# First layer's attention scores: two-term fp32r products against one plain fp32 product per head on half of the rows

## The edit

Queries and keys of the first layer are kept as plain fp32 tiles `q0` and `k0` of 128 rows. ScalarE alone copies the queries out of PSUM (one instruction, with the bias), VectorE alone the keys (one instruction, scaled); the low parts, the doubling of the keys and the zeros of `k_l` are gone. The scores of a head are one fp32 product per 128 queries over the 64 rows of that head, instead of two fp32r products over 128 rows. The two heads write different PSUM banks (`ps_s[:, slot, h]`), where before a bank held both heads of 128 queries. The products of a unit alternate between the heads, except in the first unit, where head 0 is done first. Row maxima, exponentials and turns follow the new placement. The core of the diff:

```diff
-        q_hl = carve("q_hl", [2, 2, B, LEN], F32R)
-        k_hh = carve("k_hh", [2, 2, B, LEN], F32R)
-        k_l = carve("k_l", [2, 2, B, LEN], F32R)
+        q0 = carve("q0", [2, B, LEN])
+        k0 = carve("k0", [2, B, LEN])
...
                 copied(f"q0_{m}")
-                pe.wait_ge(k0_doubled, m + 1)
-                for it in range(CH):
-                    for h in range(2):
-                        for t, kk in enumerate((k_hh, k_l)):
-                            mm = pe.matmul(ps_s[:, slot, it, h * LEN:(h + 1) * LEN],
-                                           q_hl[:, k, h, b, it * P:(it + 1) * P], kk[:, k, h, b, :],
-                                           start=t == 0, stop=t == 1)
-                    if n == 0 and it == 0:
+                copied(f"k0_{m}")
+                tiles = [(it, h) for it in range(CH) for h in range(2)]
+                if n == 0:
+                    tiles = [(it, h) for h in range(2) for it in range(CH)]
+                for i, (it, h) in enumerate(tiles):
+                    mm = pe.matmul(ps_s[:, slot, h, it * LEN:(it + 1) * LEN],
+                                   q0[HALF[h], k, b, it * P:(it + 1) * P], k0[HALF[h], k, b, :],
+                                   start=True, stop=True)
+                    if n == 0 and i == 1:
                         mm.then_inc(first_scores, 1)
                 mm.then_inc(scores_ready, 1)
...
-            pe.wait_ge(k_l_zeroed, 1)
             for n in range(B):
                 scores0(n)
...
-            def copy_q0(m):
-                src, k = ready(f"q0_{m}"), m % 2
-                for h in range(2):
-                    dve.wait_ge(q0_hi_ready, m * 2 + h + 1)
-                    own, other = HALF[h], HALF[1 - h]
-                    ins = low(q_hl[other, k, h].rearrange("p b l -> p (b l)"), src[own], ALU.add,
-                              col_of("r_w_bias", m)[own], q_hl[own, k, h].rearrange("p b l -> p (b l)"))
-                copied(f"q0_{m}", ins)
-
             def copy_k0(m):
 
-                src, k = ready(f"k0_{m}"), m % 2
-                for h in range(2):
-                    dve.wait_ge(k0_hi_ready, m * 2 + h + 1)
-                    own, other = HALF[h], HALF[1 - h]
-                    ins = low(k_l[own, k, h].rearrange("p b l -> p (b l)"), src[own], ALU.mult, SCALE0,
-                              k_hh[own, k, h].rearrange("p b l -> p (b l)"))
-                copied(f"k0_{m}", ins)
-                for h in range(2):
-                    own, other = HALF[h], HALF[1 - h]
-                    ins = nc.vector.tensor_copy(k_hh[other, k, h].rearrange("p b l -> p (b l)"),
-                                                k_hh[own, k, h].rearrange("p b l -> p (b l)").bitcast(F32))
-                ins.then_inc(k0_doubled, 1)
+                src = ready(f"k0_{m}")
+                copied(f"k0_{m}", nc.vector.tensor_scalar(k0[:, m % 2].rearrange("p b l -> p (b l)"), src, SCALE0, None,
+                                                          ALU.mult))
...
             def row_max0(n):
                 dve.wait_ge(scores_ready, n + 1)
-                nc.vector.tensor_reduce(negmax[:, n % 4, 0:4], ps_s[:, n % 2].rearrange("p a (h l) -> p (a h) l", h=2),
+                nc.vector.tensor_reduce(negmax[:, n % 4, 0:4], ps_s[:, n % 2].rearrange("p h (i l) -> p (h i) l", i=CH),
                                         AX.X, ALU.max, negate=True).then_inc(max_ready, 1)
...
-            dve.wait_ge(zeros_set, 1)
-            nc.vector.tensor_copy(k_l[:].rearrange("p k h b l -> p (k h) (b l)"),
-                                  zeros[:, None, :].broadcast_to([P, 4, B * LEN])).then_inc(k_l_zeroed, 1)
             for s in range(SRC):
                 split_z(s)
                 split_first(s)
             dve.wait_ge(col_loaded, 16)
-            dve.wait_ge(k_l_zeroed, 1)
-            copy_q0(0)
             copy_k0(0)
...
-                (copy_q0, copy_k0)[b](m + 2)
+                if b == 1:
+                    copy_k0(m + 2)
...
             def copy_q0(m):
                 src = ready(f"q0_{m}")
-                for h in range(2):
-                    own = HALF[h]
-                    nc.scalar.activation(q_hl[own, m % 2, h].rearrange("p b l -> p (b l)"), src[own],
-                                         ACT.Identity, bias=col_of("r_w_bias", m)[own], scale=1.0).then_inc(q0_hi_ready, 1)
-
-            def copy_k0(m):
-                src = ready(f"k0_{m}")
-                for h in range(2):
-                    own = HALF[h]
-                    nc.scalar.activation(k_hh[own, m % 2, h].rearrange("p b l -> p (b l)"), src[own], ACT.Copy,
-                                         scale=SCALE0).then_inc(k0_hi_ready, 1)
+                copied(f"q0_{m}", nc.scalar.activation(q0[:, m % 2].rearrange("p b l -> p (b l)"), src, ACT.Identity,
+                                                       bias=col_of("r_w_bias", m), scale=1.0))
 
             def exps0(n):
                 act.wait_ge(first_max if n == 0 else max_ready, n + 1)
                 slot = n % 4
                 for j in range(4):
-                    it, h = divmod(j, 2)
+                    h, it = divmod(j, 2)
                     if n == 0 and j == 2:
                         ins.then_inc(first_exp, 1)
                         act.wait_ge(max_ready, 1)
-                    ins = nc.scalar.activation(probs[:, slot, j * LEN:(j + 1) * LEN], ps_s[:, n % 2, it, h * LEN:(h + 1) * LEN],
+                    ins = nc.scalar.activation(probs[:, slot, j * LEN:(j + 1) * LEN], ps_s[:, n % 2, h, it * LEN:(it + 1) * LEN],
                                                ACT.Exp, bias=negmax[:, slot, j:j + 1], scale=1.0,
                                                accum_out=psum_row[:, slot, j:j + 1])
                 ins.then_inc(exp_done, 1)
...
                 copy_pt(n)
-                (copy_q0, copy_k0)[b](m + 2)
+                if b == 0:
+                    copy_q0(m + 2)
```

More of the change, by code:

```diff
@@ L248, in xattn_stack @@
         zeros_set = sem("zeros_set")
-        k_l_zeroed = sem("k_l_zeroed")
         pads_set = sem("pads_set")
@@ L256, in xattn_stack @@
         z_split = sem("z_split")
-        q0_hi_ready = sem("q0_hi_ready")
-        k0_hi_ready = sem("k0_hi_ready")
-        k0_doubled = sem("k0_doubled")
         w_ready = [sem(f"w_ready{k}") for k in range(3)]
@@ L463, in turn0 @@
                         for it in range(CH):
-                            at = (it * 2 + h) * LEN + jt * P
+                            at = (h * CH + it) * LEN + jt * P
                             mm = pe.transpose(ps_t[:, jt, (h * CH + it) * P:(h * CH + it + 1) * P],
@@ L962, in recip, with first_row_max, first_recips @@
                 nc.vector.reciprocal(rsum[:, n % 4, 0:heads], psum_row[:, n % 4, 0:heads]).then_inc(recip_ready, 1)
[L964 to L973, removed]
+            def first_row_max(h):
+                dve.wait_ge((first_scores, scores_ready)[h], 1)
+                nc.vector.tensor_reduce(negmax[:, 0, h * 2:h * 2 + 2], ps_s[:, 0, h, :].rearrange("p (i l) -> p i l", i=CH),
+                                        AX.X, ALU.max, negate=True).then_inc((first_max, max_ready)[h], 1)
+            def first_recips(h):
+                dve.wait_ge((first_exp, exp_done)[h], 1)
+                at = slice(h * 2, h * 2 + 2)
+                nc.vector.reciprocal(rsum[:, 0, at], psum_row[:, 0, at]).then_inc((first_recip, recip_ready)[h], 1)
             def first_normalize():
@@ L1015, in _ @@
             row_max0(1)
-            copy_q0(1)
             copy_k0(1)
@@ L1517, in _ @@
             copy_q0(0)
-            copy_k0(0)
             round_w(1)
@@ L1522, in _ @@
             copy_q0(1)
-            copy_k0(1)
             exps0(1)
```

## The program it belongs to

```python
q, k, v = jnp.split(w_heads, 3, axis=1)           # w_heads: Wq_i @ z + Wi_i @ u, per half of the sequence
q = q.reshape(bsz, N_HEAD, D_HEAD, qlen)          # N_HEAD 16, D_HEAD 64, qlen 256
k = k.reshape(bsz, N_HEAD, D_HEAD, klen)
v = v.reshape(bsz, N_HEAD, D_HEAD, klen)
rq = q + r_w_bias[None, :, :, None]
score = jnp.einsum('bndi,bndj->bnij', rq, k) * SCALE
prob = jax.nn.softmax(score, axis=-1)
attn_vec = jnp.einsum('bnij,bndj->bndi', prob, v)
...
return (x - m) * jax.lax.rsqrt(var + LN_EPS)
```

## Baseline

| | us |
|---|---|
| median of 3 runs (lowest, highest) | 264.79 (264.71, 264.89) |
| profiled execution: span of its slowest core | 264.0 |
| spans of its 8 cores | 257.7 to 264.0 |
| PE busy in that span | 233.3 (88%) |
| DVE busy | 187.2 (71%) |
| ACT busy | 159.3 (60%) |
| POOL busy | 85.3 (32%) |

### Its profile

How to read it: one execution, slowest core, us unless ns; L and a number is a source line. 1 busy time by engine, 2 the same in 40 slices (tenths; PEclk the granted TensorE clock), 3 DMA queues, 4 the chain that set the end, 5 groups by cost and what they waited for, 6 DMA issues and landing times.

```text
span 264.0 us, 5280 instructions; the slowest of 8 cores (257.7 to 264.0 us)
## 1 busy us (share of the span) xinstructions
PE 233.3 (88%) x2058; PEld 192.1 (73%) x2058; DVE 187.2 (71%) x341; ACT 159.3 (60%) x428; POOL 85.3 (32%) x76
## 2 busy tenths in 40 slices
PE   8639998988989899999999999999998989886751
PEld 2529887877878778878788789887657878674540
DVE  4496978878887775337799994374976357999953
ACT  3534696969668675622558559108639338989910
POOL 7071245626364622342120215958211020000101
PEclk9986999999999999999999999999999999999995
DMA  6979225230600000000098000000000000000000
GB/s 148 303 249 327 100 84 161 120 119 2 248 2 0 2 1 0 2 0 0 5 324 304 12 0 2 0 2 1 0 2 2 0 1 2 0 2 0 4 20 22
DMA packets 4697, 17.03 MB, mean 64 GB/s; under 512 B 704, under 2 KB 2496, under 8 KB 4032
## 3 DMA queue, kind: packets, MB, share of 16 engines
q1 hardware_dynamic: 4672, 16.68, 19.1%
HBM read 16.42 MB, written 0.26 MB: 63 GB/s over the span
## 4 chain that ended last, share of the span: by engine, by line
PE 63%; DVE 24%; ACT 6%; issue 2%; DMA 2%; SPq 0%; POOLq 0%; ACTq 0%; POOL 0%; DVEq 0%
PE ps_w L417 8%; PE ps_s L443 7%; PE ps_s L606 6%; DVE k_hh L947 5%; DVE k_l L924 4%; PE ps_t L567 4%; PE ps_t L475 4%; DVE probs L1095 4%; PE ps_w L659 3%; PE ps_t L465 3%; DVE negmax L1103 3%; PE ps_w L429 3%; PE ps_w L668 3%; PE ps_s L621 3%; PE ps_s L668 3%; PE ps_w L497 2%
## 5 line engine op out<-in xcount | busy, mean ns | idle before, releaser
L1551 ACT ACTIVATE probs<-probs,negmax 128x128 f32<-128x128 f32 (+1 forms) x128 | 44.0, 418 | 15.4 <-DVE negmax L1103 15.1
L1718 POOL TENSOR_TENSOR probs<-probs,rsum 128x1024 f32<-128x1024 f32 (+1 forms) x16 | 29.5, 1842 | 51.6 <-DVE rsum L962 46.9
L1500 ACT ACTIVATE probs<-ps_s,negmax 128x256 f32<-128x256 f32 x64 | 29.5, 476 | 6.8 <-DVE negmax L967 5.9
L1558 ACT COPY pt<-ps_t 128x512 f32<-128x512 f32 x40 | 21.6, 581 | 13.9 <-PE ps_t L567 13.6
L1110 DVE RECIPROCAL sums_inv<-ps_s 64x128 f32<-64x128 f32 (+1 forms) x20 | 19.1, 956 | 15.3 <-PE ps_s L623 7.5
L1103 DVE TENSOR_REDUCE negmax<-probs 128x4 f32<-128x512 f32 (+1 forms) x40 | 26.6, 673 | 0.6
L443 PE MATMUL ps_s<-k_hh,q_hl 128*128 128x256 f32 x64 | 18.5, 318 | 8.9 <-DVE k_hh L947 8.9
L567 PE MATMUL ps_t<-ident,probs 128*128 128x128 f32 x160 | 21.9, 277 | 0.6 <-ACT probs L1551 0.6
L1482 ACT ACTIVATE q_hl<-ps_w,col 64x512 fp32r<-64x512 f32 x16 | 10.9, 683 | 18.2 <-PE ps_w L417 18.0
L567 PEld LDWEIGHTS ps_t<-ident,probs 128*128 128x128 f32 x160 | 17.9, 141 | 4.8 <-issue 2.4
L1095 DVE SCALAR_TENSOR_TENSOR probs<-ps_s,mask_t 128x512 f32<-128x512 f32 x24 | 16.4, 683 | 6.6 <-PE ps_s L699 3.8
(11 more groups left out here) (165 smaller groups left out, 586.5 us busy)
## 6 DMA issues: line engine op xcount, KB each, us to landing
w_raw<-w_dram SPq DMA_DIRECT2D x7, 768.0 KB, 5.8
m_w<-wm_dram SPq DMA_DIRECT2D x2, 2048.0 KB, 14.4
a_w<-wa_dram SPq DMA_DIRECT2D x2, 1024.0 KB, 11.5
row<-rows_dram SPq DMA_DIRECT2D x1, 1376.0 KB, 14.2
w_raw<-w_dram SPq DMA_DIRECT2D x3, 256.0 KB, 6.5
a_w<-wa_dram SPq DMA_DIRECT2D x1, 704.0 KB, 7.1
wo<-wo_t_dram SPq DMA_DIRECT2D x1, 512.0 KB, 14.7
z_raw<-x_dram SPq DMA_DIRECT2D x1, 256.0 KB, 3.3
```

The lines of the kernel that those rows point to most:

```text
L1500: ins = nc.scalar.activation(probs[:, slot, j * LEN:(j + 1) * LEN], ps_s[:, n % 2, it, h * LEN:(h + 1) * LEN], ACT.Exp, bias=negmax[:, slo ...
L1551: ins = nc.scalar.activation(part, part, ACT.Exp, bias=negmax[:, n % 4, j:j + 1], scale=1.0)
L1558: nc.scalar.copy(pt[:, half, :], ps_t[:, half, :]).then_inc(pt_copied[half], 1)
L1718: nc.gpsimd.tensor_tensor(pv, pv, rsum[:, n % 4, first:4].unsqueeze(2).broadcast_to(list(pv.shape)), ALU.mult).then_inc(probs_ready, 1)
```

## On the chip

Change in run time: -2.7%.

| | before | after |
|---|---|---|
| median, us | 264.75 | 257.82 |
| ratio, 95% interval | | 0.9731 (0.9706 to 0.9757) |
| profiled execution: time, span of its slowest core, us | | 257.42, 255.6 |
| spans of the 8 cores, us | 257.7 to 264.0 | 254.1 to 255.6 |
| PE busy, us | 233.3 (88%) | 233.5 (91%) |

The kernel is 6.9 us faster. The forecast was 253.8 us: the direction and the range (250.3 to 258.6) held, but 11.0 us of gain were expected. TensorE is busy for as long as before in a shorter span, so it pauses less; VectorE has lost 33 us of work. One of the four runs after the change took 291.5 us, with four cores at a granted clock of 0.81 to 0.89, and ratios and intervals in this document leave such slow runs out.

The account below looks back on a forecast made before the run. TensorE was taken to set the first layer's pace, except where it waits for VectorE's chain. Terms 5.5 - 0.8 + 4.8 + 1.4 - 0.9 + 1.0 = 11.0 us gained gave 253.8 us, between 250.3 and 258.6.

Parts of the forecast that it names:

- TensorE sets the pace except in that wait, and one copy of 0.7 us is covered: First layer: TensorE waits 8.9 us behind key projections; one PSUM copy, about 0.7 us, is covered by value and turn projections.
- The first scores start at 14.1 us, and the clock gives 1.0 us: Opening: scores start at 14.1 instead of 19.61 us, 5.5 us gained; half the low clock's cost saved, 1.0 us.
- the terms for this stretch: Opening: 5.5 us gained by earlier scores, 0.8 us lost in the first unit, 1.0 us gained from the clock.
- The first unit takes its heads one after the other, 0.8 us lost: First unit's scores: heads in sequence take 1.73 us, like full fp32 products, instead of 0.95: 0.8 us lost.
- The halves of the rows overlap as those of the columns do: Score products: row halves overlap, 1.01 us for eight instructions; if not, 15 units cost 1.73 us, another 10.8 us.
- 15 units at 1.01 instead of 0.95 us, 0.9 us lost: Scores of 15 units: new products priced at 1.01 us, as in the values' product, instead of 0.95: 0.9 us lost.
- The six later waits give 4.8 us and the products behind them 1.4: First layer after the opening: six waits vanish, 4.8 us; products behind them take 0.95 instead of 1.19 us, 1.4 us.

## Review

### Why the forecast had the direction right and the size wrong

**The main cause** of the 6.9 us is that TensorE no longer waits for VectorE's chain behind the key projection: two low parts of 0.69 us and two doubling casts. It cost 8.9 us in seven waits on the slowest core (6.5 to 6.8 us on the other seven), and after the change no such wait is left. With the single copies but two fp32r products of 128 rows a head, as before (the low parts left out), the kernel took 253.12 us, 12 us less than before; with the old copies and the new products 266.51 us, 0.3% more than before. So the copies are the gain, and the products a cost.

**The low clock behind the wait went with it.** On the slowest core before, the 16 score instructions behind the longest wait took 3.75 us at a granted clock of 0.50; on the three cores at full clock they took 2.14 or 2.15 us. After the change the granted clock from 15.5 to 27 us was 0.98 to 1.00 on all eight cores, where it had been 0.70 on the slowest and 0.85 on four more. With this goes that a core at full clock gained only about 4 us (258.25 to 254.1 us, medians) and the cores that set the time 7 to 8. How the extra gain of these cores divides between this and a longer wait is an estimate from rows: 1.8 us for the clock on the slowest core. No run isolates it.

**The wait was that long because of GpSimd.** A cast of 64 x 512 elements from SBUF to SBUF took VectorE 0.42 us alone, 0.885 us on average and 2.62 us at most on the slowest core, and the stretched ones ended only after GpSimd's split of the weights (2.4 us) had. With that split cut to 16 columns in the kernel before, all casts took 0.42 us, the wait shrank from 8.9 to 1.0 us, and the time fell to 258.95 us. The Trainium skill's page "SBUF — State Buffer" says in its section on the two separate sides of SBUF that the port pair VectorE and GpSimd share is an exclusive lock, held for a whole instruction. The trace agrees: the low parts, which read one input from PSUM, kept 0.69 us beside the same splits, and the casts, from SBUF to SBUF, did not.

**Step by step.** (A unit is one pair of heads of one batch element, and the layer has 16.)

- "TensorE sets the pace except in that wait, and one copy of 0.7 us is covered": right. From 25 to 102 us the chain is TensorE alone.
- "The first scores start at 14.1 us, and the clock gives 1.0 us": wrong in each part, near in the sum. They started at 17.16 us on the slowest core. The first projections began 0.8 us later than before, behind the waits for the first inputs, and 21 of their instructions ran at half of full speed, 1.2 GHz (4.85 us, 0.21 us apart and no longer 0.12). Where the clock stayed at 2.4 GHz, on core 7, the scores started at 15.38 us, held by the transfer of the values' weights. In return the 16 score instructions took 1.93 instead of 3.75 us, so the lower clock that cost 1.8 us there was recovered whole, and not by half. The low clock ahead of the scores is no price of the change as far as the runs show: four of the eight cores of the kernel before had 0.74 there too. The third unit's scores started 5.1 us earlier; the terms for this stretch summed to 5.7 us. That a late start and a recovered clock nearly cancelled is luck. With the wait filled by products of zeros the kernel before took 265.04 us, but the filling outlasted the wait by 1.1 us, so this says little about the clock's worth.
- "The first unit takes its heads one after the other, 0.8 us lost": wrong, nothing was lost. With that order in all units the time was 257.56 us and a unit's scores 1.07 us, as with alternating heads.
- "The halves of the rows overlap as those of the columns do": right. The same fp32 products over 128 zero-padded rows took 1.73 us a unit instead of 1.06, and the kernel 264.80 us, no less than before.
- "15 units at 1.01 instead of 0.95 us, 0.9 us lost": **this term was mis-sized, and it is the step that failed.** It should have been 4.7 us. A unit's scores took 1.06 us, and the projection of unchanged code behind them 1.62 instead of 1.44: 0.3 us a unit. With 128-row products in their place, fp32r or plain fp32, that projection is at 1.44 and 1.43 us. I had priced the new product by its neighbour, the values' product, and left out what going in and out of it does to the instructions around. That price could be read before the change: 16 equal instructions took 1.98 us behind the values' product, which uses halves of the columns, and 1.79 us behind the turn, which uses the whole array. The Trainium skill's page "TensorEngine Tiling (Array Packing)" says under its key properties that a change of the tiling mode drains the engine. The trace agrees in that both kinds of halves cost the group behind them 0.18 to 0.19 us, and products over all 128 rows do not; what happens inside the engine the runs do not show.
- "The six later waits give 4.8 us and the products behind them 1.4": right in kind. Of these 6.2 us the dearer products took 4.2 (14 units at 0.3 us), which leaves 2.0; from the third unit's scores to the end of the layer the trace shows 2.6 us.

With 4.7 us in place of 0.9 the forecast would have been 257.6 us. That this meets the measured 257.82 us so closely owes something to the opening, where two errors nearly cancelled.

### What to carry to other kernels

A copy chain that gates TensorE is worth what TensorE waits for it, not its busy time: 33 us of VectorE's work went and 8.9 us of waiting with it. Before shortening such a chain, look for SBUF-to-SBUF instructions whose duration varies, and at what GpSimd does beside them. Compare the cores before pricing a wait: the slowest core's 8.9 us were 6.5 to 6.8 on the others, and its clock behind the wait was lower. Products on halves of the array are priced together with the instruction behind them: a unit of eight such instructions between products of the whole array cost 0.3 us here, which is cheap once or twice and 4.7 us over sixteen units.

### What the runs showed of the hardware that was not expected

- Plain fp32 products of 64 rows overlap whatever their order in the program: two of one half ahead of two of the other took 1.07 us, alternating ones 1.06 us, on the whole array 1.73 us.
- Sixteen equal instructions on the whole array took 1.79 us behind others of the whole array and 1.98 us behind products on halves of the columns; behind products on halves of the rows twelve took 1.62 instead of 1.44 us.
- An SBUF-to-SBUF cast of 0.42 us stretched to 2.62 us beside a GpSimd instruction of 2.4 us; a change elsewhere that shifted the two against each other moved the mean cast from 0.75 us (0.885 on the slowest core) to 0.66 us.
- The clock of the opening differs from core to core. Before, from 9 to 15.5 us, four cores had a granted clock of 0.74 and four 1.00; after, two had 0.50 or 0.51, three 0.74 to 0.76 and three 1.00. From 15.5 to 27 us, behind the wait, five cores had 0.70 to 0.85 before; with the wait gone all eight had 0.98 to 1.00, and with the wait filled by products of zeros all eight had 1.00. These are single executions.
